# A loop over expert tiles: tokens transposed two tiles ahead, the second half's low part a round later

**Profiler page.** One profiled execution on the slowest core, in us unless ns is written; L12 is line 12 of the kernel. 1 busy time (PEld: TensorE's weight loads), 2 busy tenths in 40 slices (PEclk: granted clock), 3 DMA queues, 4 the chain that ended last, 5 costly groups with the idle time before them and its releaser, 6 DMA issues. The chain is left out here.

```text
span 1024.5 us, 16421 instructions
## 1 busy us (share of the span) xinstructions
PE 685.2 (67%) x3539; PEld 435.3 (42%) x3540; DVE 682.9 (67%) x1663; ACT 488.3 (48%) x1030; POOL 606.6 (59%) x585
## 2 busy tenths in 40 slices
PE   3944544545445677676765587158989999899894
PEld 2622322223223344343333476125556556556563
DVE  4757877788788888666575477835555655555662
ACT  2423644544555565544444155435455555555552
POOL 6777777777777777777777442034444444444432
PEclk9865555555555555555555698589999999999997
DMA  8887778888978988777776398469798999999882
GB/s 245 269 293 257 264 274 293 298 292 268 327 281 262 333 304 274 248 237 231 229 233 221 101 368 311 135 145 151 126 161 151 151 155 156 152 154 158 140 141 48
DMA packets 233485, 226.38 MB, mean 221 GB/s; under 512 B 166723, under 2 KB 196890, under 8 KB 231126
## 3 DMA queue, kind: packets, MB, share of 16 engines
q1 hardware_dynamic: 199108, 151.77, 51.8%
q0 software_dynamic: 32272, 71.54, 27.8%
q10 hardware_dynamic: 2050, 2.49, 0.8%
HBM read 105.82 MB, written 85.09 MB: 186 GB/s over the span
## 5 line engine op out<-in xcount | busy, mean ns | idle before, releaser
L650 POOL DMA_INDIRECT arena<-h_rows,arena x379 | 385.1, 1016 | 116.4 <-issue 80.5
L788 ACT ACTIVATE ps<-arena 128x256 f32<-128x256 f32 x416 | 187.1, 471 | 187.9 <-DMA arena<-h_rows,arena 153.1
L1062 DVE SCALAR_TENSOR_TENSOR arena<-arena,ps 128x256 f32<-128x256 f32 x416 | 196.7, 473 | 118.5 <-ACT ps L788 112.4
L1687 PE MATMUL ps<-arena,xs 128*128 x672 | 157.8, 385 | 45.3 <-DMA xs<-xs 44.5
L1515 POOL DMA_INDIRECT xs<-ffn_in,q_tok x56 | 60.3, 1076 | 166.1 <-DMA out_dram<-xs,q_tok 60.9
L1636 DVE SCALAR_TENSOR_TENSOR xs<-ps,k,arena 128x512 f32<-128x512 f32 x112 | 84.0, 750 | 72.0 <-PE ps L1687 70.4
L1642 DVE SCALAR_TENSOR_TENSOR xs<-xs,sh 128x512 f16<-128x512 f32 x112 | 84.1, 751 | 70.5 <-ACT xs L1594 70.5
L1523 POOL DMA_INDIRECT out_dram<-xs,q_tok x56 | 88.5, 1580 | 62.6 <-ACT xs L1602 55.4
L1687 PEld LDWEIGHTS ps<-arena,xs 128*128 128x128 f16 x672 | 66.1, 99 | 122.6 <-issue 60.9
L1586 ACT ACTIVATE xs<-xs 128x512 f32<-128x512 f32 x112 | 69.6, 622 | 58.3 <-DVE xs L1636 56.6
L1594 ACT ACTIVATE xs<-xs,sh 128x512 f16<-128x512 f32 x112 | 80.8, 722 | 30.3 <-ACT xs L1586 22.3
(11 more groups left out here) (261 smaller groups left out, 1106.7 us busy)
## 6 DMA issues: line engine op xcount, KB each, us to landing
running_max<-arena SPq DMA_DIRECT2D x104, 512.0 KB, 4.5
arena<-in_L_ffn_W_dram SPq DMA_DIRECT2D x16, 1024.0 KB, 6.5
w_parts<-arena SPq DMA_DIRECT2D x8, 1024.0 KB, 11.0
arena<-h_rows,arena POOLq DMA_INDIRECT x379, 4.1
arena<-w_parts SPq DMA_DIRECT2D x5, 1024.0 KB, 8.4
arena<-in_L_ffn_b_dram SPq DMA_DIRECT2D x8, 512.0 KB, 7.3
early_columns<-arena SPq DMA_DIRECT2D x4, 896.0 KB
h_rows<-arena SPq DMA_DIRECT2D x25, 128.0 KB, 3.6
```

The source lines that it names most:

```text
L650: pool.indirect_dma_start(gath[:, s, :], None, h_dram, bass.IndirectOffsetOnAxis(index, 0), bounds_check=last_h, oob_is_err=False)\
L788: act.activation(scaled(g, s), gath[:, s, :], ACT.Copy, scale=col(w_e, g * G + s)).then_inc(s_scaled, 1)
L1062: dve.scalar_tensor_tensor(out=run[:, k, s, :], in0=before, scalar=col(flag, g * G + s), in1=scaled(g, s), op0=ALU.add, op1=ALU.max).then_ ...
L1687: last = pe.matmul(ps[:, HP[q] + half, :], tgT[:, q, a, c, :], w.rearrange("p a h -> p (a h)"), start=(c + a + b == 0), stop=(c == KD - 1 ...
```

**Timings so far.**

| what | value |
|---|---|
| median of 3 runs | 1028.27 us (1027.61 to 1032.82) |
| profiled execution, its own time | 1026.31 us |
| its span in the profile | 1024.5 us |
| TensorE matmul busy over the span | 685.2 us (67%) |
| VectorE busy | 682.9 us (67%) |
| ScalarE busy | 488.3 us (48%) |
| GpSimd busy | 606.6 us (59%) |
| DMA queue q1 (transposes among it), share of 16 engines | 51.8% |
| DMA queue q0 (gathers and adds) | 27.8% |

**Computes.**

```python
# x: (3125, 256) after the graph layer, layer-normed for xf; W1: (8, 256, 1024); W2: (8, 1024, 256)
gate_logits = xf @ Wg + bg
top_w, top_i = jax.lax.top_k(gate_logits, 2)
top_w = jax.nn.softmax(top_w, axis=-1)
w_dense = jnp.sum(jax.nn.one_hot(top_i, E, dtype=xf.dtype) * top_w[..., None], axis=1)
for e in range(E):
    h = jax.nn.gelu(xf @ W1[e] + b1[e], approximate=False)
    out = out + w_dense[:, e:e + 1] * (h @ W2[e] + b2[e])
x = x + out
```

**Modification.** SyncE now issues the token transposes of tiles 0 and 1 first, and in round n that of tile n + 2, then the second half of tile n - 1, then the first half of tile n. VectorE makes the low part of a tile's second half between the two biases of the next tile, where before it stood behind the low part of the first half of its own tile. Two waits now also hold in the unrolled last turn.

```diff
--- before.py
+++ after.py
@@ -1539,16 +1539,22 @@
                         sp.wait_ge(s_hp, 2 * (n - 1))
                     sp.dma_start(tgT[:, n % 2].rearrange("p a c t -> p (a c) t"), tg[:, n % RING, 0:D].bitcast(F16),
                                  transpose=True).then_inc(s_xt[n % 2], 16)
+
+                def turn_h(n, half):
+                    sp.wait_ge(s_hl, 2 * n + half + 1)
+                    if n >= 2:
+                        sp.wait_ge(s_yp, 2 * (n - 2) + half + 1)
+                    sp.dma_start(hidT[n % 2][half], parts[:, n % 2, half].rearrange("p a k -> p (a k)"),
+                                 transpose=True).then_inc(s_ht[half][n % 2], 16)
                 turn_x(0)
+                turn_x(1)
                 for n in range(MOE_TILES):
-                    if n + 1 < MOE_TILES:
-                        turn_x(n + 1)
-                    for half in range(2):
-                        sp.wait_ge(s_hl, 2 * n + half + 1)
-                        if n >= 2:
-                            sp.wait_ge(s_yp, 2 * (n - 2) + half + 1)
-                        sp.dma_start(hidT[n % 2][half], parts[:, n % 2, half].rearrange("p a k -> p (a k)"),
-                                     transpose=True).then_inc(s_ht[half][n % 2], 16)
+                    if n + 2 < MOE_TILES:
+                        turn_x(n + 2)
+                    if n:
+                        turn_h(n - 1, 1)
+                    turn_h(n, 0)
+                turn_h(MOE_TILES - 1, 1)
 
 
 
@@ -1623,19 +1629,18 @@
             def _(dve):
                 def keep_weights(n, u, rounds):
                     dve.wait_ge(s_xg[u % RING], rounds * 16 + 16)
-                    if not isinstance(n, int):
+                    if not isinstance(n, int) or n >= RING:
                         dve.wait_ge(s_yw, n - RING + 1 + CREDIT)
                     dve.tensor_copy(wts[:, u % RING, :], tg[:, u % RING, D:XW]).then_inc(s_wk, 1)
 
-                def bias_h(n, q, e):
-                    for half in range(2):
-                        dve.wait_ge(s_hp, 2 * n + half + 1)
-                        if n is not FIRST:
-                            dve.wait_ge(s_hl, 2 * (n - 1) + half + 1)
-                        b = b1_s[:, bass.ds(e, 1), half * 512:(half + 1) * 512].rearrange("p a h -> p (a h)")
-                        dve.scalar_tensor_tensor(out=pre[:, half * 512:(half + 1) * 512],
-                                                 in0=ps[:, HP[q] + half, :], scalar=col(k1, e), in1=b,
-                                                 op0=ALU.mult, op1=ALU.add).then_inc(s_pre, 1)
+                def bias_h(n, q, half, e):
+                    dve.wait_ge(s_hp, 2 * n + half + 1)
+                    if n is not FIRST:
+                        dve.wait_ge(s_hl, 2 * (n - 1) + half + 1)
+                    b = b1_s[:, bass.ds(e, 1), half * 512:(half + 1) * 512].rearrange("p a h -> p (a h)")
+                    dve.scalar_tensor_tensor(out=pre[:, half * 512:(half + 1) * 512],
+                                             in0=ps[:, HP[q] + half, :], scalar=col(k1, e), in1=b,
+                                             op0=ALU.mult, op1=ALU.add).then_inc(s_pre, 1)
 
                 def low_h(n, q, half, e):
                     dve.wait_ge(s_hh, 2 * n + half + 1)
@@ -1653,23 +1658,28 @@
                 def tile_round(it, u, e, more_x, more_h):
                     n = it * RING + u
                     if more_h:
-                        bias_h(n + H_AHEAD, u % 2, e[u + H_AHEAD])
-                        low_h(n + H_AHEAD, u % 2, 0, e[u + H_AHEAD])
+                        bias_h(n + H_AHEAD, u % 2, 0, e[u + H_AHEAD])
+                    if more_h or u + 1 < RING:
+                        low_h(n + 1, (u + 1) % 2, 1, e[u + 1])
+                    if more_h:
+                        bias_h(n + H_AHEAD, u % 2, 1, e[u + H_AHEAD])
                     if more_x:
                         keep_weights(n + X_AHEAD, u + X_AHEAD, it + (u + X_AHEAD) // RING)
                     if more_h:
-                        low_h(n + H_AHEAD, u % 2, 1, e[u + H_AHEAD])
+                        low_h(n + H_AHEAD, u % 2, 0, e[u + H_AHEAD])
                     bias_y(n, u, e[u])
                 keep_weights(0, 0, 0)
                 keep_weights(1, 1, 0)
                 dve.wait_ge(s_w, W_LOADS * 16)
                 e = first_experts(dve)
-                for n in range(H_AHEAD):
-                    bias_h(n, n, e[n])
-                    low_h(n, n, 0, e[n])
-                    if n == 0:
-                        keep_weights(2, 2, 0)
-                    low_h(n, n, 1, e[n])
+                bias_h(0, 0, 0, e[0])
+                bias_h(0, 0, 1, e[0])
+                low_h(0, 0, 0, e[0])
+                bias_h(1, 1, 0, e[1])
+                low_h(0, 0, 1, e[0])
+                bias_h(1, 1, 1, e[1])
+                keep_weights(2, 2, 0)
+                low_h(1, 1, 0, e[1])
                 pipeline(dve, tile_round)
 
             @block.tensor
@@ -1678,7 +1688,7 @@
 
                 def up(n, q, e, pairs_done):
                     pe.wait_ge(s_xt[q], 16 * (pairs_done + 1))
-                    if not isinstance(n, int):
+                    if not isinstance(n, int) or n >= H_AHEAD:
                         pe.wait_ge(s_pre, 2 * (n - 1))
                     for half in range(2):
                         for c in range(KD):
```

**Outcome.** New time over old: 0.9649, so faster.

The kernel takes 993.17 us (median of 4 runs, 991.32 to 993.91) where the kernel before took 1027.94 us (median of 4, on the same chip): ratio 0.9649, 95% interval 0.9615 to 0.9683, 34.8 us less. The sign of the forecast was right, its size was not: 14 us had been forecast, and the time lies 8 us under the lower end of the range.

What follows compares the result with a forecast made beforehand. The prediction took TensorE's waits for tokens, queued on SyncE, to hold the loop: 21.9 / 240 x about 320 us = 29 us, half taken for DMA load, 14 to 15 us gained. It forecast 1014 us, range 1001 to 1026 us.

Steps and rivals of the forecast that it cites:

- the lower end of the range: Whole kernel: 1001 us, the bottom of a forecast range of 1001 to 1026 us held 8 times in 10.
- what the wait was and that it would go: Expert loop: TensorE waits for tokens queued on SyncE behind two halves; issued about 5 us earlier, part of the wait goes.
- which low part: Chain ahead of the token issue: the second half's low part, 0.76 us, was said to leave the path.
- the halving: Expert loop: fuller DMA engines lengthen landings and return part of the wait, so 14 to 15 us of 29 are gained.
- the 29 us: Expert loop: gain if the token wait vanished everywhere, 21.9 us in 240 scaled to about 320 us.
- 5.31 us a round: Expert loop: TensorE's busy work per round from 840 to 880 us, in a round of 6.0 us.
- the price for the second half: Expert loop: its transpose starts about 3 us later, yet at 4 us a landing comes about 1 us before its matmuls.
- The strongest way to miss: Expert loop: DMA engines at 0.96 already set the pace, the second half comes late; 0.2 us lost a round, 1039 us.

**Why the prediction was right in its sign and wrong in its size.**

**Main cause.** TensorE waited for transposed tokens because SyncE, which takes its DMA issues in order, held those of tile n + 2 behind both halves of tile n. With the tokens of tile n + 2 moved ahead of the halves of tile n, and nothing else but the two waits of the last turn, the kernel took 984.3 us against 1029.11 us before (ratio 0.958, 0.9533 to 0.9627), and TensorE was busy 200.00 us of 200. The whole change took 993.17 us against 1027.94 us.

**Right: what the wait was and that it would go.** The prediction read the chain as a low part of 0.76 us, issues of 1.23 and 1.29 us, 4.01 us of landing and then the product, and said that the tokens would be issued about 5 us earlier. In the kernel before they were issued 5.21 us after the product that frees their buffer had ended (868.86 to 874.07 us). After the change it is 0.08 us, and they are used 8.5 us after the issue; TensorE's wait for them fell from 44.5 us in 33 times to 10.7 us in 2 times, those of the first two tiles.

**Misread: which low part.** The prediction took the 0.76 us at 870.58 us for the low part of the second half. It is that of the first. The second half's ran from 871.88 to 872.63 us, beside the first half's issue, which ended at 872.59 us; the second issue began at 872.68 us. So the second half's low part lengthened the chain there by no more than 0.04 us, and to move it off the path could bring next to nothing:

```profile
870.58 0.75 DVE L1642 SCALAR_TENSOR_TENSOR xs<-xs,sh 128x512 f16<-128x512 f32 x1 [0.81 <-ACT xs L1594]
...
871.88 0.75 DVE L1642 SCALAR_TENSOR_TENSOR xs<-xs,sh 128x512 f16<-128x512 f32 x1 [0.46 <-ACT xs L1594]
```

**Wrong: the halving.** The failed step was "I take half: 14 to 15 us": the DMA engines, shown 0.96 busy, would fill up, landings would lengthen and turn part of the wait back. The whole of the 29 us went: TensorE's idle time in the loop fell by 29.2 us, and after the first two tiles `up` had no wait for tokens left. The share of the engines did rise, over 200 us from 0.92 to 1.00, and with the tokens alone moved to 0.98, yet TensorE had no gap there. Two things were run together. A share near one does not say that the engines can take no more: they moved 154 GB/s at 0.92 and 168 to 169 GB/s at 0.98 to 1.00, and shares of 1.05 were listed. The page "Perfetto Trace Analysis" of the Trainium skill says so in its section "Identifying the Most-Contended Engine": for DMA, occupancy is not the measure to use, "since 16 DMA engines make occupancy misleading". By that rule, the trace agrees: the share did not tell where the limit was. And a longer landing costs nothing when there is slack: tokens issued 8.5 us ahead can land after 4 or 5 us. Nor did the landings of the halves lengthen by their median, which is 4.0 us in both kernels between 760 and 960 us; the longest went from 5.5 to 6.1 us.

The DMA load did have a price in the kernel before, by another road. Without the gathers of all but four tiles the old order took 1007.57 us against 1029.11 us, as tokens then landed in 2.5 and not 3.4 us (medians), on the path. It lengthened the landings on the path, and the new order took the landings off the path.

**Mis-sized: the full gain.** The sum scaled 21.9 us in 240 to a loop of 320 us and called the resulting 29 us the most there was; the loop became 34.2 us shorter. Three terms were off. The waits are not even: the loop, 338.8 us long, held 33.8 us of waits for tokens without those of the first two tiles, 8.2 us of it in four waits between 684 and 716 us, ahead of the stretch that was scaled. Against that, the other waits grew by 4.4 us, so that the idle time fell by 29.2 us after all; that this meets the 29 is partly luck. And TensorE's busy time, which the prediction left as it was at 5.31 us a round, fell by 5.0 us, as there were fewer stops: with no gap a round takes 5.21 us.

**Right: the price for the second half.** The prediction gave its transpose about 1 us of slack after a move of 3 us. It was issued 9.3 us after the start of its tile's product where it had been 6.5. The trace shows one that was issued at 848.50 us, landed after 5.26 us and made TensorE wait 0.24 us, and 2.3 us of such waits in all, 1.1 at the longest; a second profile of the same kernel has 0.4 us. The strongest way to miss, a loop 0.2 us a round slower, did not come.

**VectorE's half of the change** was taken as part of the mechanism, as if it were needed to clear the path. It isn't. With VectorE put back and SyncE's new order kept, the kernel took 989.23 us beside 991.36 us for the whole change on the same chip (ratios 0.9603 and 0.9642, overlapping intervals), and the loop 299.7 beside 304.5 us in the profiles. With VectorE's order alone and SyncE's old one it took 1133.07 us in one run, 104 us more than before, as every token transpose then stood behind a low part that waited for the next tile's product.

**What to carry to other kernels.**

In a queue that is taken in order, put what the bottleneck needs soonest at the point where its buffer becomes free, ahead of work that waits for a later result; find the candidates where the chain shows an issue that starts only because the one before it ended. Size the gain by the wait over the whole stage, less the start-up, add what the bottleneck's own work loses by each stop, and don't discount the sum for a high DMA share alone: ask what slack the moved transfer gets, and compare that with its landings. When a change has two halves, run each alone: here one carried everything, and the other, alone, cost 104 us in its one run.

**What the runs showed of the hardware that was not expected.**

- The DMA share in a stretch of 40 us went up to 1.06, and with SyncE's new and VectorE's old order TensorE ran 200 us without a gap at 1.02, so this figure has no hard ceiling at one and is no proof of a limit.
- The landing of the same token transpose went with how much else was under way: from its issue 2.5 us (2.4 to 2.7) without gathers, 3.4 us (2.7 to 4.4) with them in the kernel before. With VectorE's new order and SyncE's old one, a loop of 8.0 us a round at a share of 0.63, it was 2.6 us (2.4 to 3.1).
- In that slow loop TensorE's granted clock was 0.92 over 200 us, where it was busy 149.71 us in short pieces; in all the others it was 1.00. The product at 806.37 us, after a wait of 2.13 us, took 4.37 us there, the next, at 814.45 us, 2.76 us. The rounds that begin with them took nearly the same, 8.08 and 8.04 us, and the one after 7.69 us, so the lower clock cost no more than some tenths of a microsecond a round here, where a round was 2 us longer than in the kernel before.
- GpSimd's gather instruction took 1268 and 1294 ns on average in the two traces of the whole change, 1076 ns before, 1044 to 1051 ns in the three with the tokens ahead and VectorE's old order, and 1045 ns with VectorE's new order and SyncE's old one. So neither order alone lengthened it. GpSimd had idle time, and whether it cost anything, and why it is so, wasn't tried.

```profile
L1515 POOL DMA_INDIRECT xs<-ffn_in,q_tok x56 | 71.0, 1268 | 80.8 <-DVE xs L1634 44.0
```

```profile
L1515 POOL DMA_INDIRECT xs<-ffn_in,q_tok x56 | 58.9, 1051 | 96.7 <-DVE xs L1632 66.6
```

The first line is of the changed kernel, the second of the kernel with only the tokens moved; the number behind the busy time is the mean in ns.
